# Curvature flow with both curvatures added to the image by accumulating transfers, and a new division of work between VectorE, GpSimd and ScalarE

### Which function is being tuned?

```python
def step(u, _):
    ux, uy, uxx, uxy, uyy = _derivs(u)          # 3x3 and 5x5 stencils, clipped at +-10
    g2 = ux * ux + uy * uy
    denK = jnp.maximum(1.0 + g2, EPS)
    K = jnp.clip((uxx * uyy - uxy * uxy) / (denK * denK + EPS), -5.0, 5.0)
    denH = jnp.sqrt(1.0 + g2 + EPS)
    H = ((1.0 + uy * uy) * uxx - 2.0 * ux * uy * uxy + (1.0 + ux * ux) * uyy) / (2.0 * denH ** 3 + EPS)
    H = jnp.clip(H, -5.0, 5.0)
    diff = jnp.clip(alpha * K + beta * H, -1.0, 1.0)
    u = u + DT * diff
    u = jnp.pad(u[:, :, 1:-1, 1:-1], ((0, 0), (0, 0), (1, 1), (1, 1)), mode='edge')
    return (u, None)
u, _ = jax.lax.scan(step, x, None, length=10)
return 0.7 * u + 0.3 * x
```

### What was edited?

The high part of the split (image rounded to float32r) moves from ScalarE to GpSimd. The clip of K moves from VectorE to GpSimd. The last sum of H's numerator moves from GpSimd to VectorE, which keeps it in the PSUM bank pair that held the inverse for H before; the inverse now overwrites its input in SBUF. H is scaled by beta and DT when it is multiplied out, into a new pair of tiles `hout`, clipped there, and added to the image by a second accumulating transfer, which GpSimd issues after the first has landed; VectorE's own add to the image goes. The borders are moved one period later, the low part is taken one period earlier (in the same period as the high part), and the orders of the engines change. The scratch for the descriptors of software transfers is set to 8192.

```diff
-        par = sb("par", [P, 6])
-        a_raw, b_raw, a_dt, b_dt, a_top, a_low = (par[:, i:i + 1] for i in range(6))
+        hout = pair("hout")
+        par = sb("par", [P, 8])
+        a_raw, b_raw, a_dt, b_dt, a_top, a_low, b_top, b_low = (par[:, i:i + 1] for i in range(8))
...
-        inverse = slot[3]
+        num_h = slot[3]
...
             def edge_columns(t, c):
                 u = half_rows(c)
-                sp.wait_ge(updated, done(t, c))
+                if tame:
+                    sp.wait_ge(h_added[c % 2], added(t, c))
+                else:
+                    sp.wait_ge(updated, done(t, c))
...
             def period(t, k, kind, r):
                 filling = k % 2 == 0 and kind != "tail" and not (kind == "last" and k == CHUNKS - 2)
                 image, j = (k + 2) % CHUNKS // 2, (k + 2) % 4 // 2
+                c = k - 3
+                if exists(kind, c):
+                    edge_columns(t, c)
+                c = k - 4
+                ending = exists(kind, c) and ends(kind, c)
+                if ending:
+                    sp.wait_ge(blended, r * CHUNKS + (c % CHUNKS + 1))
+                    sp.sem_inc(stage_done, 1)
+                    if goes_on(kind, c):
+                        load_half(r + 1, c % CHUNKS)
                 if filling:
                     sp.wait_ge(lo_ready, split_done(t, k - 5))
                     sp.sem_inc(split_whole, 1)
@@ -314,20 +334,11 @@
                         sp.wait_ge(product[LAST_FIELD], done(t, k - 1))
                     exchange(image, j, 0)
                 c = k - 3
-                ending = exists(kind, c) and ends(kind, c)
-                if ending:
-                    sp.wait_ge(blended, r * CHUNKS + (c % CHUNKS + 1))
-                    sp.sem_inc(stage_done, 1)
-                    if goes_on(kind, c):
-                        load_half(r + 1, c % CHUNKS)
-                c = k - 2
                 if exists(kind, c):
-                    edge_columns(t, c)
+                    edge_rows(t, c)
                 if filling:
                     exchange(image, j, 1)
-                if exists(kind, c):
-                    edge_rows(t, c)
-                c = k - 3
+                c = k - 4
                 if ending and c % 2:
                     store(r, c % CHUNKS // 2)
...
+            def high(t, c):
+                nc.gpsimd.tensor_copy(split_rows(c, 0), half_rows(c)).then_inc(hi_ready, 2)
...
+            def next_high(t, c, kind, r):
+                if ends(kind, c):
+                    pool.wait_ge(x_in[c % CHUNKS], r * 16 + 32)
+                else:
+                    pool.wait_ge(rows_done[c % CHUNKS], t + (16 if c >= 0 else 0))
+                high(t, c)
...
-            def numerator_h(t, c):
-                pool.wait_ge(cross_term, done(t, c))
-                pool.wait_ge(sum_h, done(t, c))
-                nc.gpsimd.tensor_tensor(ux2[c % 2][:, :], ux2[c % 2][:, :], cross[c % 2][:, :],
...
+            def clip_k(t, c):
+                K = slope[c % 2][:, 1, :]
+                pool.wait_ge(k_ready, done(t, c))
+                nc.gpsimd.tensor_scalar(K, K, a_top, a_low, ALU.min, ALU.max).then_inc(k_clipped, 2)
...
+            def add_h(t, c):
+                pool.wait_ge(k_added[c % 2], added(t, c))
+                pool.wait_ge(h_clipped, done(t, c))
+                pool.sem_inc(h_taken, 1)
+                pool.dma_start(half(c), hout[c % 2][:, :], accum_op=ALU.add).then_inc(h_added[c % 2], 16)
+
             def period(t, k, kind, r):
-                if exists(kind, k - 5) and goes_on(kind, k - 5):
-                    low(t, k - 5)
+                splitting = exists(kind, k - 4) and goes_on(kind, k - 4)
                 if exists(kind, k - 1):
                     second_terms(t, k - 1)
-                    numerator_h(t, k - 1)
+                if exists(kind, k - 2) and tame:
+                    add_h(t, k - 2)
+                if splitting:
+                    next_high(t, k - 4, kind, r)
+                if exists(kind, k - 1):
+                    clip_k(t, k - 1)
                     if tame:
                         add_k(t, k - 1)
-
+                if splitting:
+                    low(t, k - 4)
+
...
             def copy_ux(t, c, fresh):
                 act.wait_ge(ready["ux"], done(t, c))
                 if not fresh:
-                    act.wait_ge(num_h_ready, done(t, c - 2))
+                    act.wait_ge(cross_term, done(t, c - 2))
                 nc.scalar.activation(cross[c % 2][:, :], ps["ux"][:, :], ACT.Copy).then_inc(ux_copied, 2)
 
             def square_ux(t, c, fresh):
                 if not fresh:
-                    act.wait_ge(h_ready, done(t, c - 2))
+                    act.wait_ge(num_h_ready, done(t, c - 2))
                 nc.scalar.activation(ux2[c % 2][:, :], ps["ux"][:, :], ACT.Square).then_inc(ux2_ready, 2)
...
-            def square_slope(t, c):
+            def square_slope(t, c, fresh):
                 act.wait_ge(slope_ready, done(t, c))
+                if not fresh:
+                    if tame:
+                        act.wait_ge(k_added[c % 2], added(t, c - 2))
+                    else:
+                        act.wait_ge(diff_sum, done(t, c - 2))
                 nc.scalar.activation(slope[c % 2][:, 1, :], slope[c % 2][:, 0, :], ACT.Square).then_inc(slope2_ready, 2)
...
-            def inverse_h(t, c, first):
+            def inverse_h(t, c):
+                s = slope[c % 2][:, 0, :]
                 act.wait_ge(log_ready, done(t, c))
-                if not first:
-                    act.wait_ge(h_ready, done(t, c - 1))
-                nc.scalar.activation(inverse[:, :], slope[c % 2][:, 0, :], ACT.Exp, scale=-1.0).then_inc(inv_h_ready, 2)
+                nc.scalar.activation(s, s, ACT.Exp, scale=-1.0).then_inc(inv_h_ready, 2)
...
             def period(t, k, kind, r):
                 first = kind == "first" and k == 0
                 fresh = kind == "first" and k < 2
                 if exists(kind, k - 1):
                     square_uxy(t, k - 1, kind == "first" and k == 1)
-                    power(t, k - 1)
                     inverse_k(t, k - 1)
                 if exists(kind, k):
                     copy_ux(t, k, fresh)
                     square_ux(t, k, fresh)
+                if exists(kind, k - 1):
+                    power(t, k - 1)
+                    log_power(t, k - 1)
                 if exists(kind, k - 3) and ends(kind, k - 3):
                     scale(r, k - 3)
-                if exists(kind, k - 4) and goes_on(kind, k - 4):
-                    next_high(t, k - 4, kind, r)
                 if exists(kind, k - 1):
-                    log_power(t, k - 1)
+                    inverse_h(t, k - 1)
                 if exists(kind, k):
                     square_uy(t, k, fresh)
-                if exists(kind, k - 1):
-                    inverse_h(t, k - 1, kind == "first" and k == 1)
-                if exists(kind, k):
                     copy_uyy(t, k, first)
-                    square_slope(t, k)
+                    square_slope(t, k, fresh)
                     logs(t, k)
...
-                    ALU.mult).then_inc(cross_term, 2)
+                stt(num_h[:, :], cross[c % 2][:, :], -2.0, ps["uxy"][:, :], ALU.mult, ALU.mult).then_inc(cross_term, 2)
+
+            def numerator_h(t, c):
+                dve.wait_ge(sum_h, done(t, c))
+                dve.wait_ge(cross_term, done(t, c))
+                nc.vector.tensor_tensor(num_h[:, :], ux2[c % 2][:, :], num_h[:, :], ALU.add).then_inc(num_h_ready, 2)
...
-            def curvature_h(t, c):
+            def curvature_h(t, c, fresh):
                 dve.wait_ge(num_h_ready, done(t, c))
                 dve.wait_ge(inv_h_ready, done(t, c))
...
+                if tame and not fresh:
+                    dve.wait_ge(h_added[c % 2], added(t, c - 2))
+                stt(hout[c % 2][:, :], num_h[:, :], b_dt, slope[c % 2][:, 0, :], ALU.mult, ALU.mult).then_inc(h_ready, 2)
...
             def clip_h(t, c):
-                Hh = slope[c % 2][:, 0, :]
+                Hh = hout[c % 2][:, :]
                 dve.wait_ge(h_ready, done(t, c))
-                nc.vector.tensor_scalar(Hh, Hh, CURVATURE_CLIP, -CURVATURE_CLIP, ALU.min, ALU.max).then_inc(h_clipped, 2)
+                nc.vector.tensor_scalar(Hh, Hh, b_top, b_low, ALU.min, ALU.max).then_inc(h_clipped, 2)
...
             def update(t, c):
-                K, Hh = slope[c % 2][:, 1, :], slope[c % 2][:, 0, :]
+                K, Hh = slope[c % 2][:, 1, :], hout[c % 2][:, :]
                 dve.wait_ge(h_clipped, done(t, c))
-                if tame:
-                    dve.wait_ge(k_added[c % 2], t * 4 + 16 * (c // 2 + 1))
-                    stt(half(c), Hh, b_dt, half(c), ALU.mult, ALU.add).then_inc(updated, 2)
-                    return
                 dve.wait_ge(k_clipped, done(t, c))
-                stt(Hh, Hh, b_dt, K, ALU.mult, ALU.add).then_inc(diff_sum, 2)
```

(82 more changed lines are left out.)

7 lines of the change are left out of this document (removed).

### Where does the old version spend its time?

The page is one execution under the profiler, slowest core; times in us unless marked ns, Lnnn a source line. Parts: engine busy times, 40 slices in busy tenths (PEclk is TensorE's granted clock), DMA queues, the critical chain, the costliest instruction groups (busy, mean ns, idle before and its releaser), DMA issues. The chain is left out here.

```text
span 36501.2 us, 454331 instructions
## 1 busy us (share of the span) xinstructions
PE 33772.8 (93%) x126400; PEld 23151.7 (63%) x126400; DVE 31990.7 (88%) x30550; ACT 32936.7 (90%) x33722; POOL 21179.6 (58%) x10245
## 2 busy tenths in 40 slices
PE   5999999999999999999999999999999999989999
PEld 3666666666666666666666666666666666656666
DVE  8999999999999999999999999999999999991111
ACT  5999999999999999999999999999999999993333
POOL 3666666666666666666666666666666666660000
PEclk9999999999999999999999999999999999999999
DMA  6555555555555555555555555555555555553333
GB/s 220 129 130 129 129 124 124 130 129 129 130 130 129 130 129 124 122 130 130 130 130 129 129 129 129 126 120 129 130 129 129 129 130 130 130 113 87 87 87 87
DMA packets 3056143, 4603.99 MB, mean 126 GB/s; under 512 B 2307140, under 2 KB 2307268, under 8 KB 2733380
## 3 DMA queue, kind: packets, MB, share of 16 engines
q1 hardware_dynamic: 2686276, 3247.70, 35.8%
q0 software_dynamic: 368640, 1342.34, 19.5%
HBM read 582.33 MB, written 268.44 MB: 23 GB/s over the span
## 5 line engine op out<-in xcount | busy, mean ns | idle before, releaser
L646 PE MATMUL tame_slot<-tame_split,tame_M 128*128 128x512 f32 x51200 | 15682.4, 428 | 1820.1 <-DVE tame_ux L523 1315.9
L646 PE MATMUL tame_slot<-tame_halo,tame_M 128*128 128x512 f32 x51200 | 14235.0, 400 | 0.0
L646 PEld LDWEIGHTS tame_slot<-tame_split,tame_M 128*128 128x128 f32 x51200 | 9272.1, 189 | 6519.2 <-issue 2368.9
L646 PEld LDWEIGHTS tame_slot<-tame_halo,tame_M 128*128 128x128 f32 x51200 | 9692.9, 189 | 2494.2
L373 POOL DMA_DIRECT2D tame_U<-tame_slope x2560 | 2242.4, 876 | 10744.4 <-DVE tame_slope L577 10414.3
L367 POOL TENSOR_TENSOR tame_ux<-tame_ux,tame_cross 128x1024 f32<-128x1024 f32 x2560 | 7232.3, 2825 | 434.0 <-POOL tame_ux L361 432.6
L361 POOL TENSOR_TENSOR tame_ux<-tame_ux,tame_uy 128x1024 f32<-128x1024 f32 x2560 | 6815.6, 2662 | 45.7 <-DVE tame_uy L523 45.7
L355 POOL TENSOR_TENSOR tame_split<-tame_U,tame_split 128x1024 fp32r<-128x1024 f32 x2560 | 6415.1, 2506 | 21.6 <-ACT tame_split L397 21.6
L656 PE MATMUL tame_slot<-tame_uxy,tame_unit 128*128 128x512 f32 x10240 | 5024.8, 613 | 777.5 <-ACT tame_uxy L426 710.0
L435 ACT ACTIVATE tame_slope<-tame_slope 128x2048 f32<-128x2048 f32 x2560 | 4909.9, 1918 | 235.0
L656 PEld LDWEIGHTS tame_slot<-tame_uxy,tame_unit 128*128 128x128 f32 x10240 | 1748.5, 190 | 3064.7 <-DVE tame_slot L546 1823.9
(11 more groups left out here) (75 smaller groups left out, 41392.2 us busy)
## 6 DMA issues: line engine op xcount, KB each, us to landing
tame_halo<-tame_split SPq DMA_DIRECT2D x2560, 520.0 KB
tame_U<-tame_slope POOLq DMA_DIRECT2D x2560, 512.0 KB, 5.5
tame_halo<-tame_split SPq DMA_DIRECT2D x2560, 260.0 KB
tame_halo<-tame_split SPq DMA_DIRECT2D x5120, 65.0 KB
tame_U<-in_x SPq DMA_DIRECT2D x256, 512.0 KB, 4.6
tame_stage<-in_x SPq DMA_DIRECT2D x128, 1024.0 KB, 7.2
mixed<-tame_stage SPq DMA_DIRECT2D x128, 1024.0 KB, 6.9
out<-res SPq DMA_DIRECT2D x672, 192.0 KB
```

The costliest lines, as they stand in the source:

```text
L646: last = nc.tensor.matmul(ps[name][:, b * BANK:(b + 1) * BANK], M[0:lanes, matrix, :], rows(c, part)[:, b * y:(b + 1) * y, :], start=(n < ...
```

### How fast was the old version?

| what | before |
|---|---|
| time, median of 3 runs | 36531.35 us (36519.8 to 36532.21) |
| span of the profiled execution (its time is this span) | 36501.2 us |
| PE busy (TensorE products) | 33772.8 us, 93% |
| ACT busy (ScalarE) | 32936.7 us, 90% |
| DVE busy (VectorE) | 31990.7 us, 88% |
| POOL busy (GpSimd) | 21179.6 us, 58% |
| DMA, share of 16 engines: hardware queue, software queue | 35.8%, 19.5% |

### What was expected?

No single engine was taken to bound the kernel; ScalarE, VectorE and TensorE would end near 11.3 to 11.8 us, with waits 11.9 us a chunk. 2560 x 11.9 + 4170 = about 34630 us; predicted 34600 us, range 33700 to 36000 us.

### What happened to the run time?

Slower: a run takes 12.5% more time than it did.

The changed kernel takes 41092.07 us (median of 4 runs, 41081.77 to 41107.87) against 36531.78 us for the kernel before (median of 4): ratio 1.1249, 95% interval 1.1235 to 1.1262. It is 4560 us slower; 34600 us was forecast.

A forecast was written before the change was run, and what follows sets the result against it.

The forecast's parts named there:

- ScalarE loses 1.07 us and comes to 11.3 us: Per chunk, ScalarE, the fullest engine at 12.37 us, loses the rounding of the image, 1.07 us, leaving 11.3 us.
- VectorE comes to 11.3 us: Per chunk, VectorE's 12.11 us loses image add 1.28 and K clip 0.81, gains sum 1.21 and H product 0.06.
- GpSimd needs 9.2 us and has slack: Per chunk, GpSimd's 8.27 us loses a 2.83 us sum and gains copy, clip and a 0.88 us issue: 9.2 us.
- Waits between engines of equal load bring 11.9 us: Engines end near 11.3 to 11.8 us; waits between them and the blend's wait for later borders give 11.9 us a chunk.
- The DMA engines go to about 85% of a shorter chunk: The second accumulating transfer adds 22% of the DMA engines' time to a 57% share: about 85% of a shorter chunk.
- The chain from add to border to split has slack: The chain from image add through border to split gets longer, but spans periods with slack; no time was added for it.
- The way to end slower that was named: GpSimd's copy and clip take 2.83 us each, plus about 1 us landing wait: 13.0 us a chunk, 37450 us; slower: 0.14.

### Why was the prediction wrong?

The forecast was 34600 us, from 12.64 to 11.9 us a chunk (half an image); measured were 41092 us and 14.43 us a chunk. The main cause: in the changed order GpSimd takes the low part of the split (the image less its rounded high part) just when VectorE sums the squares of the slopes, both operations read two tensors from SBUF, and the sum takes 2.50 us instead of 1.23 us. It does so in a ring of waits (a loop in which each operation waits for the one before it, so that a chunk takes at least one turn) without slack: product for K on VectorE, clip of K, issue of the transfer and low part on GpSimd, sum of squares and six more operations on VectorE, and the next product for K, 14.2 us a turn. With the low part held back until the sum was done, and nothing else changed, the sum was back at 1.23 us and the kernel at 38386 us, which takes 58% of the excess away (ratio 1.0526 instead of 1.1249). In the kernel before, with the low part moved beside the sum and no second transfer, the sum went from 1.23 to 2.67 us and the time to 43911 us. And in the changed kernel itself 32 of 693 sums in a stretch of 10000 us met no computing operation of GpSimd; they took 1.21 to 1.22 us, with the same transfers around them. The step of the prediction that failed is that every operation which the change leaves alone would keep its old duration.

The Trainium skill has this as a rule: on the page "SBUF — State Buffer", section "Who interferes with whom", "A DVE instruction with two SBUF inputs contends with a GpSimd instruction that reads SBUF, not with one that only writes it". The trace agrees with the first half, with 2.56 us for the sums that began beside GpSimd's subtraction and 1.21 to 1.22 us for those that met none; no run here tests the second half.

- ScalarE loses 1.07 us and comes to 11.3 us. The direction was right; the size was not quite: it was busy 11.65 us a chunk, 0.72 us less than the 12.37 us before. Its operations overlap in the profile: before, their durations add up to 13.43 us a chunk where the engine was busy 12.37 us. That sum fell by 1.04 us, about as forecast, but the busy time by less. In any case its work didn't set the pace: it stood idle 1712 us in 10000 ahead of the square of the sum alone.
- VectorE comes to 11.3 us. This is the step that failed. The sum over changed operations was right (new sum 1.23 us, new product 1.28 us), but it left every old operation at its old duration. VectorE was busy 12.81 us a chunk, and 1.27 us of that is what the sum of squares grew by.
- GpSimd needs 9.2 us and has slack. The load was right, 9.03 us, with the copy at 1.33 us and the clip at 1.20 us. Slack in load is not slack in time: the low part stands between the clip of K and the sum of squares that it holds, so GpSimd became a link of the ring although it was idle for over a third of each chunk.
- Waits between engines of equal load bring 11.9 us. This failed as well. The new order puts the product for H ahead of the sum of squares, and so a ring through nine operations of ScalarE lies under the first one: with the low part out of the way a turn took 12.81 us, still over the 12.41 us of before. With the product for H moved to the next period, the determinant earlier and the copy of uyy ahead of the inverse of H, a turn took 12.19 us and the kernel 36875 us (ratio 1.0114). All this was run on top of the held-back low part: the moves of the product and the determinant together took the kernel from 38386 to 37840 us, and the copy of uyy from there to 36875 us. What each is worth alone is not shown.
- The DMA engines go to about 85% of a shorter chunk. Per chunk the size was right: 0.71 x 14.43 = 10.2 us against 0.85 x 11.9 = 10.1 us. It was not the cause: with the same transfers the sum went back to 1.23 us.
- The chain from add to border to split has slack. For the transfers it held in the kernel as changed, where GpSimd waited 9.8 us in 10000 for K's transfer to land. For the borders it did not quite: the blend, whose wait for the later borders the prediction named without a price, waited 0.24 us a chunk (169.5 / 693) against 0.02 us before. And it does not hold in general: with the low part ahead of the clip of K, GpSimd waited 4.3 us a chunk for K's landing, and in the best order, the one of 36875 us, the blend waited 0.32 us a chunk.
- The way to end slower that was named, copy and clip at 2.83 us each and a wait for K's landing, did not come about; the time went past it by another road.

What stays open: the best order is still slower than before by 1.14% (0.97 to 1.31%), or 418 us. By the trace the blend waits 0.30 us a chunk longer than before, and 0.30 us x 2560 = 770 us would be more than that; but no run moved the borders back, so this is argued and not shown. No run reached the 11.9 us a chunk of the forecast either; the best had 12.79 us.

### What carries over to other kernels?

When an order changes, ask of each instruction what it will newly run beside: here an unchanged operation doubled because another engine's unchanged operation moved under it. Ask too which of the two begins first, as the later one was held. Load per engine bounds a pipeline from below only; walk the ring from each operation back to itself through every wait, and forecast its length. And before a second transfer is put into an engine's in-order queue behind the first one's landing, look at what work covers that wait.

### What did the runs show of the hardware?

- VectorE against GpSimd. Where it began beside GpSimd's two-input subtraction for the low part, VectorE's sum of two SBUF tensors took 2.56 us on average in the changed kernel and 3.01 us in the kernel before with the low part moved, against 1.21 to 1.23 us with no computing operation of GpSimd beside it. VectorE's clip, with one SBUF tensor in and out, went from 0.78 to 1.99 us in that last run, where it began behind the start of GpSimd's two-input sum. Operations with one input in PSUM stayed at 1.21 to 1.28 us everywhere.
- The one that began later was held to the end of the other. In the changed kernel all 661 sums that began while the low part ran ended 1.08 to 1.09 us after the low part's end, whether 0.90 or 2.18 us of it was left when they began; that is a little less than the sum's own 1.21 to 1.23 us, as if it had hardly moved until then. With the low part moved in the kernel before, the 643 clips of H ended 0.55 to 0.56 us after GpSimd's sum did. The Trainium skill ("SBUF — State Buffer", section "SBUF: two separate sides") says that the one that starts first gets the shared ports for its whole instruction and the other blocks. The trace agrees: these sums and clips all began second and waited.
- GpSimd is held in the same way when VectorE begins first. In the kernel before, GpSimd's second sum for H took 2.84 us on average where it began during VectorE's clip of H (749 times), and 2.40 us where it began during a product with one input in PSUM (10 times).
- The second transfer alone does not explain why the first one landed later. K's accumulating transfer (512 KB) had a median of 5.7 us to landing in the kernel before and 7.2 us in the changed kernel with a second such transfer a chunk; but it had 7.0 us in the kernel before with only the low part moved, with no second transfer and a DMA share of 0.45 instead of 0.57. What lengthened it is open.
